# Running the last layer of a four-layer graph network from the highest node numbers down

**Profiler page.** How to read it: one execution, slowest core, us unless ns; L and a number is a source line. 1 busy time by engine, 2 the same in 40 slices (tenths; PEclk the granted TensorE clock), 3 DMA queues, 4 the chain that set the end, 5 groups by cost and what they waited for, 6 DMA issues and landing times. The chain is left out here.

```text
span 3509.3 us, 40157 instructions
## 1 busy us (share of the span) xinstructions
PE 2339.9 (67%) x11469; PEld 1794.3 (51%) x11470; DVE 2337.0 (67%) x5287; ACT 1395.0 (40%) x3709; POOL 2452.1 (70%) x2563
## 2 busy tenths in 40 slices
PE   1895004666657889883777997996676664577776
PEld 0121003444435777763665665664555553577776
DVE  4997854777776677658993442337888873356677
ACT  0000322333322323323663332333333325699997
POOL 5777776777776777753887777776777767777740
PEclk9997555555557878876777998995655556677777
DMA  5101543444442222221323449444444436122221
GB/s 111 27 14 42 168 125 97 129 135 136 136 109 54 68 68 67 64 58 44 86 83 113 150 148 117 150 143 121 118 118 117 118 89 182 35 56 68 68 69 55
DMA packets 276748, 338.43 MB, mean 96 GB/s; under 512 B 66161, under 2 KB 162164, under 8 KB 276508
## 3 DMA queue, kind: packets, MB, share of 16 engines
q1 hardware_dynamic: 200946, 296.09, 27.9%
q0 software_dynamic: 75584, 39.74, 8.8%
HBM read 185.99 MB, written 150.00 MB: 96 GB/s over the span
## 5 line engine op out<-in xcount | busy, mean ns | idle before, releaser
L2363 PE MATMUL banks<-l_terms,l_hot 128*128 x2350 | 398.3, 349 | 193.5 <-POOLq L2307 93.9
L425 POOL DMA_INDIRECT dest_ring<-x,dst_index x392 | 394.9, 1007 | 155.3 <-issue 118.9
L2363 PEld LDWEIGHTS banks<-l_terms,l_hot 128*128 128x128 f32 x2350 | 386.5, 262 | 205.8 <-issue 205.8
L2311 POOL DMA_INDIRECT l_terms<-table,table_index x392 | 371.1, 947 | 136.8 <-issue 108.8
L425 POOL DMA_INDIRECT l1a_ring<-table,table_index x392 | 371.4, 948 | 135.3 <-issue 119.2
L425 POOL DMA_INDIRECT l2b_ring<-table2b,table_index x392 | 375.6, 958 | 128.1 <-issue 119.2
L425 POOL DMA_INDIRECT l2a_ring<-table,table_index x392 | 373.4, 952 | 122.5 <-issue 118.0
L425 POOL DMA_INDIRECT l_ring<-table,src_index x392 | 369.8, 943 | 126.2 <-issue 119.2
L2330 ACT ACTIVATE l_squares<-l_count,l_targets 128x128 bf16<-128x128 f16 x1175 | 359.0, 387 | 8.3 <-DVEq L2383 3.5
L1190 PE MATMUL banks<-ident,l_n_rows 128*128 128x128 f32 x196 | 53.6, 429 | 248.5 <-ACT l_n_rows L1158 248.5
L2397 DVE TENSOR_REDUCE banks<-banks 128x256 f32<-128x512 f32 x98 | 68.2, 695 | 188.7 <-PE banks L2363 188.4
(11 more groups left out here) (404 smaller groups left out, 6588.2 us busy)
## 6 DMA issues: line engine op xcount, KB each, us to landing
table<-dest_table SPq DMA_DIRECT2D x49, 264.0 KB, 3.4
l_n_h<-table SPq DMA_DIRECT2D x49, 264.0 KB, 3.0
dest_xin<-x SPq DMA_DIRECT2D x49, 256.0 KB, 3.0
l_n_x<-x SPq DMA_DIRECT2D x49, 256.0 KB, 3.8
nodes_after<-l_n_x SPq DMA_DIRECT2D x49, 256.0 KB
table<-l_n_out SPq DMA_DIRECT2D x49, 256.0 KB, 2.6
l1a_attr<-edge_attr SPq DMA_DIRECT2D x49, 256.0 KB
edge_gaps<-l1a_gap SPq DMA_DIRECT2D x49, 256.0 KB
```

The lines of the kernel that those rows point to most:

```text
L425: pool.indirect_dma_start(out=ring[:, slot, q, :], out_offset=None, in_=table, in_offset=bass.IndirectOffsetOnAxis(ap=index[:, n * Q + q:n ...
L2311: pool.indirect_dma_start(out=term(c, 0)[:, q * F:(q + 1) * F], out_offset=None, in_=k.t3, in_offset=bass.IndirectOffsetOnAxis(ap=k.table_ ...
L2363: last = pe.matmul(k.banks[:, bass.ds(out[n], PARTS * F)].rearrange("p (t f) -> p t f", t=PARTS), hot[:, b % HOTS, n, :], data, start=Fals ...
```

**Starting point.**

| | before |
|---|---|
| time, median of 3 | 3511.09 us (3508.33 to 3513.42) |
| profiled execution: time, span | 3511.12 us, 3509.3 us |
| first and last gather of layer 3 start | 2893.7 us, 3383.1 us |
| busy in layer 3: TensorE matmuls, L2363 | 398.3 us, idle before them 193.5 us |
| busy in layer 3: ScalarE, L2330 and L2338 | 359.0 us and 166.6 us |
| VectorE waiting for TensorE before L2397 | 188.4 us |
| one drain, start to next start (3383.35 to 3386.94) | 3.59 us |
| share of the chain that ended last | ScalarE 9%, GpSimd 4%, issue 2%, DMA 1%, TensorE 1% |

**Computes.**

```python
dst = minimum((100000 * uniform(50000) ** 2.0).astype(int32), 99999)   # then sorted
src_all = concatenate([src, arange(n)])
dst_all = concatenate([dst, arange(n)])
deg = maximum(segment_sum(ones, dst_all), 1.0)
h = einsum('ni,oi->no', feature * rsqrt(deg), W)
agg = segment_sum(h[src_all], dst_all, num_segments=n)
out = relu(agg * rsqrt(deg) + bias)                    # x = x + out
```

**Change tried.** The last layer visits chunks of edges and units of nodes in descending order. The step lists are made for it: the step number counts down, chunk and drain counts are mirrored, and the block after which a unit is complete is found from its lowest node (through the next lower unit's first entry). A second small table of numbers is loaded for the nodes. The number of gathers, steps, matmuls, drains and stores is the same, and VectorE's masks still stand ahead of its drains.

```diff
@@ class StepPlan
-        self.number = sb("number", [P, k.PLANS])
+        self.number, self.node = sb("number", [P, k.PLANS]), sb("node", [P, k.PICKS])
@@ def dve_plan
-    order.note(dve.tensor_scalar(plan.unit[:], plan.unit[:], 1.0, None, ALU.add))
+    order.note(dve.tensor_scalar(plan.unit[:], plan.unit[:], -1.0, float(k.TN // UNIT), ALU.mult, ALU.add))
...
-    order.note(dve.tensor_scalar(plan.chunk[:, 0, :], plan.chunk[:, 0, :], 1.0, None, ALU.add))
+    order.note(dve.tensor_scalar(plan.chunk[:, 0, :], plan.chunk[:, 0, :], -1.0, float(k.NC), ALU.mult, ALU.add))
+    order.settle(dve.tensor_scalar(plan.lasts[:], plan.lasts[:], -1.0, float(k.STEPS - 2), ALU.mult, ALU.add))
@@ def layer3, gpsimd
-                for c in range(NC):
+                for i in range(NC):
+                    c = NC - 1 - i
                     for q in range(Q):
...
@@ def layer3, vector
-                for c in range(NC):
-                    dve.wait_ge(*k.own_loaded[c % SLOTS].at(c // SLOTS + 1))
+                for i in range(NC):
+                    c = NC - 1 - i
+                    dve.wait_ge(*k.own_loaded[i % SLOTS].at(i // SLOTS + 1))
                     at = term(c, 2).rearrange("p (q f) -> p q f", f=F)
                     dve.tensor_tensor(at, at, spread(is_end[:, c * Q:(c + 1) * Q], Q, F), ALU.mult).then_inc(k.masked.sem, 1)
...
-                for u in range(UNITS):
-                    place, c, half = u % (WINDOW // UNIT), u // 2, u % 2
+                for turn in range(UNITS):
+                    u, i = UNITS - 1 - turn, turn // 2
+                    place, half = u % (WINDOW // UNIT), u % 2
...
-                    done = dve.value_load(node_steps[u:u + 1, UNIT - 1:UNIT], min_val=1, max_val=k.BLOCKS)
-                    dve.wait_ge(k.merged.sem, done)
+                    if u:
+                        dve.wait_ge(k.merged.sem, dve.value_load(node_steps[u - 1:u, UNIT - 1:UNIT], min_val=1, max_val=k.BLOCKS))
+                    else:
+                        dve.wait_ge(*k.merged.at(k.BLOCKS))
@@ def layer3, sync: base rows, own rows and stores by NC - 1 - i
@@ def layout
-    a["step_number"] = np.ascontiguousarray(np.arange(steps, dtype=np.float32).reshape(-1, P).T)
+    a["step_number"] = np.ascontiguousarray((NC * Q + JN - 2 - np.arange(steps, dtype=np.float32)).reshape(-1, P).T)
+    nodes_up = -(-JN // P) * P
+    a["node_tile_number"] = np.ascontiguousarray(np.arange(nodes_up, dtype=np.float32).reshape(-1, P).T)
```

More of the change, by code:

```diff
@@ L1983, in _ @@
                     if turn.at == 3:
-                        dve.wait_ge(*k.plan_loaded.at(3))
+                        dve.wait_ge(*k.plan_loaded.at(4))
                         order.settle(dve.tensor_tensor(plan.start[:], plan.low[:], plan.count[:], ALU.add))
@@ L1990, in _ @@
                         at = slice(turn.at - 4 - k.PLANS, turn.at - 3 - k.PLANS)
-                        dve_count(dve, order, plan, plan.low, plan.number[:, at], plan.lasts[:, at])
+                        dve_count(dve, order, plan, plan.low, plan.node[:, at], plan.lasts[:, at])
                         order.settle(dve.tensor_scalar(plan.lasts[:, at], plan.lasts[:, at], 1.0, 0.0, ALU.subtract, ALU.max))
-                        order.settle(dve.tensor_tensor(plan.lasts[:, at], plan.lasts[:, at], plan.number[:, at], ALU.add))
+                        order.settle(dve.tensor_tensor(plan.lasts[:, at], plan.lasts[:, at], plan.node[:, at], ALU.add))
                     if turn.at == PLANNED:
@@ L2002, in _ @@
                 sp.dma_start(plan.number[:], d["step_number"]).then_inc(k.plan_loaded.sem, 16)
+                sp.dma_start(plan.node[:], d["node_tile_number"]).then_inc(k.plan_loaded.sem, 16)
                 def fetch_x(c, place):
@@ L2065, in layer2_first @@
     close_ring(k.e_stored, NC, 1)
-    k.plan_loaded.close(3)
+    k.plan_loaded.close(4)
     k.planned.close(1)
@@ L2304, in _, with arrive @@
             def _(pool):
-                def arrive(c):
-                    pool.wait_ge(*k.gathered[c % SLOTS].at(c // SLOTS + 1))
+                def arrive(i):
+                    pool.wait_ge(*k.gathered[i % SLOTS].at(i // SLOTS + 1))
                     pool.sem_inc(k.arrived.sem, 1)
-                for c in range(NC):
+                for i in range(NC):
+                    c = NC - 1 - i
                     for q in range(Q):
@@ L2312, in _ @@
                                                 in_offset=bass.IndirectOffsetOnAxis(ap=k.table_index[:, c * Q + q:c * Q + q + 1], axis=0)
-                                                ).then_inc(k.gathered[c % SLOTS].sem, 16)
-                    if c:
-                        arrive(c - 1)
+                                                ).then_inc(k.gathered[i % SLOTS].sem, 16)
+                    if i:
+                        arrive(i - 1)
                 arrive(NC - 1)
@@ L2389, in _ @@
                 order.settle(dve.reciprocal(node_isd[:], node_isd[:]))
-                for u in range(UNITS):
-                    place, c, half = u % (WINDOW // UNIT), u // 2, u % 2
+                for turn in range(UNITS):
+                    u, i = UNITS - 1 - turn, turn // 2
+                    place, half = u % (WINDOW // UNIT), u % 2
                     sums = k.banks[:, place * UNIT * P:(place + 1) * UNIT * P].rearrange("p (n w) -> p n w", w=P)
                     nodes = slice(u * UNIT, (u + 1) * UNIT)
-                    now, own = t[:, u % RING, :, :], sums[:, :, PARTS * F:]
-                    done = dve.value_load(node_steps[u:u + 1, UNIT - 1:UNIT], min_val=1, max_val=k.BLOCKS)
-                    dve.wait_ge(k.merged.sem, done)
+                    now, own = t[:, turn % RING, :, :], sums[:, :, PARTS * F:]
+                    if u:
+                        dve.wait_ge(k.merged.sem, dve.value_load(node_steps[u - 1:u, UNIT - 1:UNIT], min_val=1, max_val=k.BLOCKS))
+                    else:
+                        dve.wait_ge(*k.merged.at(k.BLOCKS))
                     order.settle(dve.tensor_reduce(own, sums[:, :, 0:2 * F].rearrange("p n (t f) -> p n f t", t=2), AX, ALU.add))
@@ L2400, in _ @@
                     order.settle(dve.scalar_tensor_tensor(own, now, 0.0, sums[:, :, 2 * F:3 * F], ALU.max, ALU.add))
-                    dve.wait_ge(*k.base_loaded[c % BASES].at(c // BASES + 1))
-                    order.note(dve.copy_predicated(base[:, c % BASES, half * UNIT:(half + 1) * UNIT, :],
+                    dve.wait_ge(*k.base_loaded[i % BASES].at(i // BASES + 1))
+                    order.note(dve.copy_predicated(base[:, i % BASES, half * UNIT:(half + 1) * UNIT, :],
                                                    spread(k.has_edges[:, nodes], UNIT, F), own))
@@ L2412, in _, with fetch_base @@
             def _(sp):
-                def fetch_base(c):
-                    sp.dma_start(base[:, c % BASES, :, :].rearrange("p n f -> p (n f)"), node_rows(k.xc, c, k.NP)
-                                 ).then_inc(k.base_loaded[c % BASES].sem, 16)
+                def fetch_base(i):
+                    sp.dma_start(base[:, i % BASES, :, :].rearrange("p n f -> p (n f)"), node_rows(k.xc, NC - 1 - i, k.NP)
+                                 ).then_inc(k.base_loaded[i % BASES].sem, 16)
                 sp.dma_start(count[:], d["count_up"][0:P].partition_broadcast(P)).then_inc(k.lists_loaded.sem, 16)
@@ L2424, in _ @@
                 sp.dma_start(node_isd[:], k.degrees).then_inc(k.lists_loaded.sem, 16)
[L2425 to L2437, removed]
+                for i in range(BASES):
+                    fetch_base(i)
+                for i in range(NC):
+                    c = NC - 1 - i
+                    if i >= SLOTS:
+                        sp.wait_ge(*k.masked.at(i - SLOTS + 1))
+                    sp.dma_start(term(c, 1), edge_rows(k.t3, k.NP, c)).then_inc(k.own_loaded[i % SLOTS].sem, 16)
+                    sp.dma_start(term(c, 2), edge_rows(k.state_rows, 0, c)).then_inc(k.own_loaded[i % SLOTS].sem, 16)
+                for i in range(NC):
+                    sp.wait_ge(*k.chosen.at(2 * (i + 1)))
+                    sp.dma_start(node_rows(d["out"], NC - 1 - i, k.NP), base[:, i % BASES, :, :].rearrange("p n f -> p (n f)")
+                                 ).then_inc(k.out_stored[i % BASES].sem, 16)
+                    ahead = i - 1 + BASES
+                    if i and ahead < NC:
                         sp.wait_ge(*k.out_stored[ahead % BASES].at(ahead // BASES))
```

**Effect.** The edit saved 0.95% of the run time.

| | before | after |
|---|---|---|
| time, median | 3510.86 us (3508.33 to 3513.42, 4 runs) | 3476.84 us (3473.76 to 3482.65, 4 runs) |
| ratio | | 0.9905, 95% interval 0.9888 to 0.9922 |
| profiled execution: time, span | 3511.12 us, 3509.3 us | 3473.76 us, 3472.0 us |
| first Square of layer 3 to the end of the span | 604.3 us (2905.0 to 3509.3) | 565.5 us (2906.5 to 3472.0) |
| ScalarE waiting for TensorE in layer 3 | 68.3 us, 15 times | 36.7 us, once |

The two bottom rows account for the gain: 68.3 − 36.7 = 31.6 us of waits and 18.2 − 12.5 = 5.7 us of tail are 37.3 of the 38.8 us by which layer 3 is shorter.

A forecast was written before the change was run, and what follows sets the result against it. ScalarE's one-hot work was taken to bound layer 3: third block merged by 2973 us, 485 us of steps to 3459, tail 9 to 3468, plus 8 for clock and drains and 2 between span and time: 3478 us, range 3464 to 3499.

The forecast's parts named there:

- gathers would cease to gate: Layer 3: descending begins with about five steps per edge tile, so the gathers, ended at 3384 us, never gate again.
- ScalarE would set the pace: Layer 3, almost throughout: ScalarE's one-hot work takes 3.52 us per eight steps, 0.44 us a step.
- TensorE would stop after two blocks: Start of layer 3: TensorE waits for VectorE's first drain, which follows all masks and the reciprocal at 2962.5 us.
- The third block: Start of layer 3: after one drain of about 3.6 us, at 2966 us, this block merges by 2973 us.
- The end of the one-hot work: ScalarE in layer 3: about 1,100 steps left after the third block, 485 us, ending at 3459 us.
- The tail: From the last one-hot to the span's end: a seven-step block and about one drain, some 9 us, before 18 us.
- a low clock and late drains: Dense start of layer 3: 8 us added for TensorE's low early clock and drains that come late.
- The other side: Layer 3's dense steps: TensorE paces, 8.5 us for each of 71 blocks, end near 3580 us; chance of slower 0.04.

**Why the prediction was right.**

**The cause.** Layer 3 was faster in descending order because its steps no longer wait for gathers. Ascending, with edges crowded at low node numbers, the first steps need a new edge tile almost each, GpSimd brings a chunk of eight in 10 us, and ScalarE's one-hot work waited 68.3 us in all, until 3134 us. In the old order with half of the gathers replaced by a plain transfer of the same bytes (which leaves out the source index of those edges) the kernel took 3441.56 us in place of 3510.8 us, and that wait was 2.7 us. In the new order the same replacement left layer 3 at 565.3 us against 565.5 us: gathers gate nothing there. Of the 38.8 us that layer 3 gained, 31.6 us are waits of ScalarE and 5.7 us a shorter tail, as one drain follows the last matmuls in place of three.

**Less than half of what order and masks gave together came from the order.** The descending start opens nodes faster than the 32 places in PSUM allow, and drains stood behind all 49 masks in VectorE's program. That gave one new wait of 36.7 us. With eight masks ahead of the first drain and one after each drain, and own rows loaded in step with them, the kernel took 3433.35 us, and ScalarE did not wait for TensorE at all. So order alone is worth about 34 us of time, and order with masks moved 77 us (3510.8 − 3433.35).

**The steps of the forecast, one by one.** It said that gathers would cease to gate and that ScalarE would set the pace at 3.52 us per eight steps: right, ScalarE was busy 99.05 to 99.08 of each 100 us from 3100 to 3400 us. Its Relu of 1,024 elements took 1.13 us. By the ScalarE page of the Trainium skill ("ScalarE: Activation LUTs", section "Rules for kernel authors"), an instruction with its bias in a 128x1 tile costs some 0.3 us and 0.83 ns per element, which makes an estimate of 1.15 us for the Relu of 1,024; the trace agrees.

It said that TensorE would stop after two blocks until the last mask and the reciprocal were through at 2962.5 us: right, it stopped after two, and the reciprocal ended at 2964.2 us, with layer 3 itself starting 1.5 us later than before. The third block was forecast to start at 2966 and merge by 2973 us; it ran from 2969.1 to 2976.0 us, 3 us late. The end of the one-hot work was forecast for 3459 us and came at 3459.5 us. That is closer than its terms: 2973 + 485 is 3458, and the work left then took 483.5 us, not 485.

**Two terms were mis-sized and offset each other.** The tail was put at 9 us and took 12.5 us: when the last one-hot ended, 3.1 us of the last full block of matmuls (3.81 us) were left, and 2.42 us of loading the last block's list followed. And 8 us were added for a low clock and late drains. In the profiled execution they cost ScalarE nothing: its only wait for TensorE was the 36.7 us already in the sum. TensorE did wait for drains seven more times, 17.5 us in all (59.7 − 42.2), but two blocks of buffer hid them. Against the profiled execution, the fastest of four at 3473.76 us, the forecast of 3478 us was 4.2 us high. That it met the median of 3476.84 us within 1.2 us is partly luck, as the executions differ by 9 us among themselves.

**The other side.** It was that TensorE would pace the dense steps (the first ones, with most steps per edge tile), at 6.96 us a block plus 1.5 us of list loading, for an end near 3580 us. Two of its prices were off. The 5.43 us that the forecast took for a block at the higher clock stand at a mean granted clock of 0.69; a block at 1.00 takes 3.81 us, and in the kernel after one such follows every block of over 6 us. And list loading does not come on top of a slow block: the block of 6.96 us started 7.17 us before the next one (3126.87 to 3134.04 in the kernel before), not 8.5 us. At the dense start of the kernel after, blocks of 6.83 us (granted clock 0.53) and 3.81 us took 13.6 us together from start to start (2969.14 to 2982.74), under the 14.1 us of ScalarE's 32 steps. From there on no two whole blocks in a row took over 6 us.

**What to carry to other kernels.**

When work consumes an input that arrives at a constant rate, and its need per step is uneven, it can pay to run the part first that does most work per unit of input: a backlog then builds up. Here the gathers took 490 us in all and the one-hot work about 517 us (1,175 steps at 0.44 us), so a backlog could cover all of them, and the change added no gather, step or drain. Then look at what the new beginning demands of everything else: here it filled a buffer at once whose release stood behind unrelated preparation in the same engine's program, and putting that preparation between the releases was worth as much again.

Gathers were on GpSimd throughout, one per 1.25 us. By the Trainium skill's "GPSIMD Engine Reference" (section "Key points"), GpSimd is the only engine to use for them. By that rule their rate could not be spread over engines as cheaply as their order could be turned; no run here tried another engine.

**What the runs showed of the hardware that was not expected.**

TensorE's clock alternated from block to block at the dense start. These rows of the kernel after show the same 32 matmuls, with the time before each:

```profile
3017.64 3.81 PE L2366 MATMUL banks<-l_terms,l_hot 128*128 x32 [0.84 <-issue]
3024.47 6.49 PE L2366 MATMUL banks<-l_terms,l_hot 128*128 x32 [3.02 <-DVE banks L2414]
3031.66 3.81 PE L2366 MATMUL banks<-l_terms,l_hot 128*128 x32 [0.70 <-issue]
3038.62 5.43 PE L2366 MATMUL banks<-l_terms,l_hot 128*128 x32 [3.15 <-DVE banks L2414]
```

The granted clock is 1.00 (2.4 GHz) in the block of 3.81 us at 3017.64, 0.56 in the one of 6.49 us, which is mostly at 1.2 GHz, and 0.69 in the one of 5.43 us at 3038.62. Here the fast blocks came after a gap of 0.7 or 0.8 us and the slower ones after about 3 us. The gap alone does not decide it: the block at 3058.88 us took 3.81 us after a gap of 2.79 us. What TensorE lost in slow blocks fell into time in which ScalarE was the slower engine anyway.

The list of the next block is loaded partly while the matmuls run. Where the next block waited for nothing but issue, it started 6.23 us after one of 3.81 us (2976.51 to 2982.74) and 6.27 us after one of 5.43 us (3011.37 to 3017.64): for these two the clock made almost no difference. After blocks of over 6 us the next one started 7.1 to 7.6 us later, with a gap of only 0.2 to 0.8 us. So the price of one slow block, with the loading added and multiplied by all blocks, gives 3580 us, while start to start over a pair of blocks fits what was measured.

Also, the first half of layer 2 ended 8 us apart in two kernels with the same code for it (its last output on ScalarE at 2378.4 and at 2370.3 us). The kernel in descending order with half of the gathers had a median 8 us below the changed kernel, over four runs each, while in the profiled executions their layers 3 were of equal length. A difference of that size in the total is no verdict on a stage until the stage's own length has been read.
